# Norms inside the last pass of a linear attention, a new order of the routing stage, and later gathers of unused tiles

## What was changed

In the last pass of the linear attention, segments 1 to 3 get an order of their own ("closing"). The out projection of the segment before, its sums of squares and its transposes come ahead of the segment's other products; the gate's projection comes after, behind a wait for `y`. VectorE takes the statistics, scales and sums of the norms of segments 0 and 1 and the first half of segment 2 there, split into a `y` part and an `x` part; GpSimd raises to the power -0.5 instead of a root on ScalarE and a reciprocal. In the routing stage two of the last norms remain, with roots on ScalarE; the four transposes and the logits come first on TensorE and the shared SwiGLU's products behind them; two pairs of banks alternate for the transposes; `dve_tokens` precedes `dve_passed` and `dve_tiles`; the down weights of experts 8 to 15 are loaded without waiting for the token sums. In the tail, GpSimd scales the norm of the second batch's used tiles before it issues the gathers of the six unused tiles, and VectorE weighs the unused tiles two jobs later. Some buffers move, and the feed-forward's SyncE, ScalarE and TensorE start with a wait for `ffn_ready`.

```diff
+    def dve_late_stats(self, dve, chain, k, n, y_wait=None):
+        for j, tile in enumerate(self.columns(k, n)):
+            if y_wait is not None and j % 2 == 0:
+                y_wait(j // 2)
+            chain.step(dve.bn_stats(self.late_stats[k][:, j, :], tile))
         chain.wait()
...
+        for j in range(TPS):
+            chain.step(dve.bn_aggr(self.late_mean_var[k][:, j, :], self.late_stats[k][:, j, :]))
         chain.wait()
...
+        dve.tensor_scalar(self.late_spread[k][:], self.late_mean_var[k][:, :, 1], LN_EPS, None, ALU.add).then_inc(self.late_known[k], 1)
 
     def pool_power(self, pool):
         pool.memset(self.power[:], -0.5).then_inc(self.powered, 1)
 
...
+    def pool_late_scale(self, pool, k, n):
         pool.wait_ge(self.powered, 1)
...
+        pool.wait_ge(self.late_known[k], n + 1)
+        pool.tensor_tensor(self.late_scale[k][:, n, :], self.late_spread[k][:], self.power[:], ALU.pow).then_inc(self.late_root[k], 1)
+    def act_late_root(self, act, k, n):
+        act.wait_ge(self.late_known[k], n + 1)
+        act.activation(self.late_square[k][:], self.late_spread[k][:], ACT.Sqrt).then_inc(self.late_root[k], 1)
+    def dve_late_affine(self, dve, chain, k, n, by_act=False):
+        dve.wait_ge(self.late_root[k], n + 1)
+        scale = self.late_scale[k][:, n, :]
+        if by_act:
+            chain.link(dve.reciprocal(scale, self.late_square[k][:]))
+        dve.scalar_tensor_tensor(self.late_shift[k][:, n, :], self.late_mean_var[k][:, :, 0], -1.0, scale, ALU.mult, ALU.mult).then_inc(self.late_affine[k], 1)
+    def dve_add_y(self, dve, chain, n):
+        for j, xs in enumerate(self.columns("x", n)):
+            chain.step(dve.scalar_tensor_tensor(xs, self.y[:, n * TPS + j, :], self.late_scale["y"][:, n, j:j + 1], xs, ALU.mult, ALU.add))
+        chain.wait()
+    def dve_late_apply(self, dve, g):
+        for j in range(TPS // 2, TPS):
+            last = dve.tensor_scalar(self.z_x(g)[:, j, :], self.keep.x[:, g * TPS + j, :], self.late_mean_var["x"][:, j, 0:1],
+                                     self.late_scale["x"][:, g, j:j + 1], ALU.subtract, ALU.mult)
+        last.then_inc(self.z_x_dve, 1)
...
+            before = 1 if self.odd_banks is None else 2
+            if g >= before:
...
+    def pool_factor(self, pool, g, norms):
+        at = self.columns(g)
+        pool.wait_ge(norms.powered, 1)
+        pool.wait_ge(self.spread_ready, g + 1)
+        pool.tensor_tensor(self.factor[:, at], self.spread[:, at], norms.power[:], ALU.pow).then_inc(self.factor_ready, 1)
...
+                closing = last_pass and seg > 0
+                if closing:
+                    if seg == 1:
+                        pe.wait_ge(wo_done, 2 * hp + 2)
+                    out_projection(pe, t - 1, 2 * t)
+                    for a in range(2):
+                        pe.wait_ge(state_sb, states(t - 1, seg - 1, a, n_states(seg - 1)))
+                    pe.wait_ge(squares_sb, 2 * t)
+                    output.pe_sums(pe, seg - 1, bank[6:8])
                 for b in range(2):
-                    if not (first and seg <= 1):
+                    if closing:
+                        pe.wait_ge(acc_sb, 2 * t - 1 + b)
...
+                if closing:
+                    output.pe_turn(pe, seg - 1, bank[6:8])
                 for a in range(2):
+                    if closing:
+                        break
...
-                if not start:
+                if closing:
+                    pe.wait_ge(output.y_ready, 2 * seg)
+                    for a in range(2):
+                        project("g", a, bank[6 + a], seg).then_inc(g_mm, 1)
+                elif not start:
...
+                closing = last and seg > 0
+                if closing:
+                    output.act_take(act, seg - 1, bank[6:8])
                 for a in range(2):
+                    if closing:
+                        break
...
+                if closing:
+                    for a in range(2):
+                        act.wait_ge(g_mm, 2 * t + 1 + a)
+                        act.wait_ge(g_sb, 2 * t - 1 + a)
+                        act.activation(th[:, a, :], bank[6 + a][:], ACT.Tanh, scale=0.5).then_inc(th_sb, 1)
+                    if seg >= 2:
+                        after.act_late_apply(act, seg - 2)
...
+                if last and seg >= 2:
+                    after.dve_late_affine(dve, norms_chain, "y", seg - 2)
+                    after.dve_add_y(dve, norms_chain, seg - 2)
...
+                closing = last and seg > 0
+                if closing:
+                    accumulate(dve, t - 1, seg - 1)
+                    output.dve_spread(dve, seg - 1, bank[6:8])
+                    if seg >= 2:
+                        after.dve_late_stats(dve, norms_chain, "x", seg - 2)
+                    after.dve_late_stats(dve, norms_chain, "y", seg - 1, lambda half: dve.wait_ge(output.y_ready, 2 * seg - 1 + half))
...
+                if closing:
+                    if seg >= 2:
+                        after.dve_late_affine(dve, norms_chain, "x", seg - 2)
...
-                    output.dve_factor(dve, seg - 1, bank[2:4])
+                if closing:
                     if seg == SEGS - 1:
                         gate_last(dve, chain, t)
-                    else:
-                        after.dve_round(dve, norms_chain, seg - 1, lambda half: dve.wait_ge(output.y_ready, 2 * seg - 1 + half), split=False)
+                    if seg == SEGS - 1:
+                        after.dve_late_affine(dve, norms_chain, "y", seg - 1)
+                        after.dve_add_y(dve, norms_chain, seg - 1)
...
-            for seg in range(SEGS - last):
+            for seg in range(SEGS):
+                if last and seg:
+                    output.pool_factor(pool, seg - 1, after)
+                    if seg >= 2:
+                        after.pool_late_scale(pool, "x", seg - 2)
+                    after.pool_late_scale(pool, "y", seg - 1)
+                    if seg == SEGS - 1:
+                        break
...
                 work.sp_load(sp, expert_down, 0, 4)
                 work.sp_load(sp, expert_down, 4, 8)
-                sp.wait_ge(router.tokens_mm, 1)
-                work.sp_load(sp, expert_down, 8, 10)
-                work.sp_load(sp, expert_down, 12, 14)
-                sp.wait_ge(router.tokens_mm, 2)
-                work.sp_load(sp, expert_down, 10, 12)
-                work.sp_load(sp, expert_down, 14, 16)
+                work.sp_load(sp, expert_down, 8, 12)
+                work.sp_load(sp, expert_down, 12, 16)
                 work.sp_store(sp)
 
             @block.gpsimd
             def _(pool):
-                norms.pool_power(pool)
+                norms.pool_late_scale(pool, "x", L - 1)
                 router.pool_constants(pool)
-                net.pool_low(pool, 0)
-                norms.pool_late_scale(pool, L - 1)
-                net.pool_low(pool, 1)
-                net.pool_low(pool, 2)
-                norms.pool_late_scale(pool, L)
-                norms.pool_late_scale(pool, L + 1)
+                for j in range(J):
+                    net.pool_low(pool, j)
                 pool.wait_ge(stored, SEGS * DMA)
                 pool.wait_ge(router.slot_token_ready, 1)
                 work.pool_gather(pool)
...
             def _(dve):
                 chain = Chain(dve, own)
 
-                def gate_and_low():
-                    router.dve_gate(dve)
-                    norms.dve_low(dve, 0)
-                norms.dve_late_round(dve, chain, L - 1, lambda half: dve.wait_ge(output.y_ready, 2 * L - 1 + half), gate_and_low)
-                norms.dve_late_round(dve, chain, L, lambda half: dve.wait_ge(output.y_ready, 2 * L + half + 1), lambda: norms.dve_low(dve, 1))
-                norms.dve_late_round(dve, chain, L + 1, None, lambda: None)
+                norms.dve_late_stats(dve, chain, "x", L - 1)
+                norms.dve_late_stats(dve, chain, "y", L, lambda half: dve.wait_ge(output.y_ready, 2 * L + half + 1))
+                norms.dve_late_affine(dve, chain, "x", L - 1)
+                router.dve_gate(dve)
+                norms.dve_low(dve, 0)
+                norms.dve_late_affine(dve, chain, "y", L, by_act=True)
+                norms.dve_add_y(dve, chain, L)
+                norms.dve_late_stats(dve, chain, "x", L)
+                norms.dve_low(dve, 1)
+                norms.dve_late_affine(dve, chain, "x", L, by_act=True)
+                norms.dve_late_apply(dve, L)
                 norms.dve_low(dve, 2)
                 norms.dve_low(dve, 3)
-                net.dve_product(dve, *STEPS[0])
                 router.dve_score(dve)
                 router.dve_shift(dve, chain)
-                net.dve_product(dve, *STEPS[1])
                 dve.wait_ge(net.up_lo, 2 * J)
                 router.dve_choose(dve, chain, 0)
+                net.dve_product(dve, *STEPS[0])
                 router.dve_choose(dve, chain, 1)
```

(139 more changed lines are left out.)

66 lines of the change are left out of this document (22 added, 44 removed).

## The computation

```python
x = L0_attn_hidden_states
x = x + _layernorm(_L0_attn_ref(_layernorm(x)))   # lightning attention: 16 heads of 128, decay, RMS norm, sigmoid gate, out projection
x = x + _layernorm(_L0_ffn_ref(_layernorm(x)))    # 16 experts, top 2 by softmax, inner 176, plus a shared SwiGLU of inner 352
x = x + _layernorm(_L1_attn_ref(_layernorm(x)))   # windows of 32 with step 16, 16 heads of 16, 2 KV groups
x = x + _layernorm(_L1_ffn_ref(_layernorm(x)))    # SwiGLU of inner 1024

def _L0_ffn_ref(...):
    scores = softmax(x @ gate_w.T)
    topk_w, topk_idx = top_k(scores, 2)
    y = sum over the two experts of topk_w * (silu(g) * u) @ w_down[e]
    return y + swiglu(x @ shared_gate_up) @ shared_down
...
```

## Baseline

| | |
|---|---|
| median of three runs | 1160.29 us (1159.36 to 1163.28) |
| the profiled execution | 1168.62 us, span 1166.8 us |
| TensorE matmul busy | 1116.0 us, 96% of the span |
| VectorE busy | 740.3 us, 63% |
| ScalarE busy | 528.4 us, 45% |
| GpSimd busy | 246.6 us, 21% |
| TensorE mean granted clock | 0.97 of full speed |
| chain that ended last | PE 10%, issue 1%, POOL 1%, then under 1% |

### Its profile

The page is one execution under the profiler, slowest core; times in us unless marked ns, Lnnn a source line. Parts: engine busy times, 40 slices in busy tenths (PEclk is TensorE's granted clock), DMA queues, the critical chain, the costliest instruction groups (busy, mean ns, idle before and its releaser), DMA issues. The chain is left out here.

```text
span 1166.8 us, 20270 instructions
## 1 busy us (share of the span) xinstructions
PE 1116.0 (96%) x7188; PEld 960.0 (82%) x7188; DVE 740.3 (63%) x1581; ACT 528.4 (45%) x978; POOL 246.6 (21%) x284
## 2 busy tenths in 40 slices
PE   8999999999999999999999998889998779899997
PEld 6998988988989899899889997755556568778897
DVE  6665665666756757747657577745554766686656
ACT  5675344344434443443443554535552366544322
POOL 1112111111111111111111102123334536323211
PEclk9999999999999999999999999799998958999999
DMA  4001001001001001001000004633333224000001
GB/s 154 10 1 37 10 1 37 9 0 36 9 0 36 9 0 38 7 0 45 0 0 1 1 2 145 214 87 105 101 96 102 74 67 146 1 1 1 19 19 37
DMA packets 28002, 48.28 MB, mean 41 GB/s; under 512 B 4803, under 2 KB 18083, under 8 KB 26787
## 3 DMA queue, kind: packets, MB, share of 16 engines
q1 hardware_dynamic: 24002, 37.62, 9.9%
q0 software_dynamic: 3456, 9.44, 3.1%
q10 hardware_dynamic: 480, 0.40, 0.1%
HBM read 35.65 MB, written 9.44 MB: 39 GB/s over the span
## 5 line engine op out<-in xcount | busy, mean ns | idle before, releaser
L823 POOL TENSOR_TENSOR linear_out_row<-linear_out_row,lin_sq 128x512 f32<-128x512 f32 x62 | 88.6, 1429 | 566.2 <-ACT lin_sq L703 563.4
L43 PE MATMUL lin_bank<-keep_xT_hi,lin_w_hi 128*128 128x512 f32 x382 | 153.4, 401 | 0.0
L778 DVE TENSOR_TENSOR lin_st<-lin_bank,lin_mask 128x512 f32<-128x512 f32 x64 | 44.3, 691 | 169.7 <-PE lin_bank L587 169.6
L44 PE MATMUL lin_bank<-keep_xT_lo,lin_w_hi 128*128 128x512 f32 x382 | 150.8, 395 | 0.0
L45 PE MATMUL lin_bank<-keep_xT_hi,lin_w_lo 128*128 128x512 f32 x382 | 150.6, 394 | 0.0
L699 ACT ACTIVATE lin_o<-lin_bank 128x512 f32<-128x512 f32 x64 | 38.3, 598 | 184.9 <-PE lin_bank L618 184.9
L614 PE MATMUL lin_bank<-lin_st,lin_v 128*128 128x128 f32 x512 | 94.0, 275 | 0.0
L618 PE MATMUL lin_bank<-lin_qd,lin_state 128*128 128x128 f32 x448 | 87.2, 276 | 0.0
L45 PEld LDWEIGHTS lin_bank<-keep_xT_hi,lin_w_lo 128*128 128x128 f32 x382 | 71.9, 188 | 17.1
L44 PEld LDWEIGHTS lin_bank<-keep_xT_lo,lin_w_hi 128*128 128x128 f32 x382 | 71.9, 188 | 14.3
L43 PEld LDWEIGHTS lin_bank<-keep_xT_hi,lin_w_hi 128*128 128x128 f32 x382 | 71.9, 188 | 14.2
(11 more groups left out here) (418 smaller groups left out, 2839.2 us busy)
## 6 DMA issues: line engine op xcount, KB each, us to landing
lin_raw<-in_wp SPq DMA_DIRECT2D x7, 1024.0 KB, 4.7
experts_up_expert_up<-in_wgu SPq DMA_DIRECT2D x16, 352.0 KB, 7.5
sorted_y<-shared_loaded SPq DMA_DIRECT2D x40, 128.0 KB
lin_raw_out<-in_wop SPq DMA_DIRECT2D x8, 256.0 KB, 2.7
tokens_x<-linear_out_row SPq DMA_DIRECT2D x4, 512.0 KB, 8.4
linear_out_row<-in_ffn_up SPq DMA_DIRECT2D x2, 1024.0 KB, 5.8
tail_q<-tail_qT SPq DMA_DIRECT2D x28, 64.0 KB, 2.0
keep_x<-in_x SPq DMA_DIRECT2D x3, 512.0 KB, 7.2
```

Of the source, the lines that this page charges most:

```text
L43: nc.tensor.matmul(out, lh, rh, start=first, stop=False, skip_group_check=skip)
L44: nc.tensor.matmul(out, lh, rl, start=False, stop=False, skip_group_check=skip)
L778: dve.tensor_tensor(C4(st[:, a, :]), C4(bank[2 + a][:]), mask[:, a:a + 1, :].broadcast_to([P, TPS, P]), ALU.mult).then_inc(st_sb, 1)
L823: pool.tensor_tensor(part, part, sq[:, a, :], ALU.add).then_inc(squares_sb, 1)
```

## Timing with the edit

Run time went down by 0.5%.

The kernel takes 1154.78 us (five runs, 1152.65 to 1155.56) against 1160.29 us before (1158.87 to 1164.89): a ratio of 0.995 with a 95% interval of 0.9927 to 0.9972, that is 5.5 us less, or 3 to 8.5 us. The profiled span is 1153.2 us against 1166.8 us.

The account below looks back on a forecast made before the run. It took TensorE as busy throughout the last pass, and serial norms on VectorE, ScalarE and GpSimd as setting the routing stage's time. Terms -7 - 3.5 + 1.5 = -9 us gave 1151.3 us, between 1143 and 1160.

Parts of the forecast that it names:

- The routing stage, forecast at 7 us: Routing stage: one of three norm rounds, about 7.5 us each, leaves the serial chain, taking 7 us off.
- three listed waits: TensorE's routing waits of 3.0, 2.5 and 3.0 us, 8.5 us in all, said to limit the gain, plus lower-clock cost.
- the cost of the lower clock: Routing stage: TensorE's clock drops to 0.57 near 735 us; its cost added to the possible gain, without a figure.
- The gathered tokens: Routing stage: a 3.0 us wait of TensorE, counted within the 8.5 us it could turn into time.
- The tail, forecast at 3.5 us: Tail: ScalarE waits 4.0 us for a scale GpSimd makes between gather issues; scale first takes off 3.5 us.
- The last pass, forecast at +1.5 us: Linear attention's last pass: moved norms cost VectorE about 7.5 us; new waits can hold TensorE up, adding 1.5 us.
- the stall of 5 us a segment: Last pass: three closing segments each stall TensorE about 5 us, routing gains at most 7 us: 1164.8 us; slower, chance 0.13.

## Review

### Why the prediction was right on direction and range, and where its terms missed

The kernel became 5.5 us faster, 1160.29 to 1154.78 us, where 9 us had been forecast within a range that holds the result; the interval of the measured gain, 3 to 8.5 us, leaves 9 us out. The main cause is the shorter serial chain of norms in the routing stage: it took 22.6 us of VectorE's time line before and takes 12.8 us after, TensorE's idle time in the stage fell from 9.4 to 3.4 us, and the stage from 58.85 to 52.77 us. With 6.62 us of idle statistics put into that chain the kernel took 1160.37 us, as long as before the change (ratio 1.0003, 0.9988 to 1.0018). Two smaller parts came on top, loads that no longer run beside the gather and a scale moved ahead of gathers, near 2.5 and 2.2 us when taken away one at a time; a longer last pass, a later feed-forward and the new order on TensorE took part of it all back.

**The routing stage, forecast at 7 us: near in size, not in what each wait was owed to.** The reason given was that the norms set when the last segment is turned, and that TensorE can gain only what it waits, 8.5 us in three listed waits. It gained 6.1 us in the stage, and the idle statistics above show that the norms do set its time. But the three waits did not all hang on them. The 3.0 us for the shared SwiGLU's weights went because TensorE takes the logits first, and it waits 2.2 us for the router's weights instead. The 2.5 us for the last normalised tiles are what the shorter chain removed outright, down to 0.8 us in two waits. The 3.0 us for the gathered tokens are the next point.

The forecast named the cost of the lower clock without a figure, and only for the routing; it gave no price to what comes behind a wait. Before, TensorE waited 3.0 us for the gathered tokens, its clock in the next 5 us was 0.66, and the experts took 110.46 us at a mean of 0.98; after, it does not wait, the clock is 1.00 and they take 108.83 us. These 1.6 us belong to the same wait. The Trainium skill (TensorE: Matmul & The Clock Gate, HAM oscillation — how this bites in real kernels) tells of a matmul kernel in which the wait for a transfer between groups of matmuls sent the engine back to half rate, so that each next group started at the low clock; the 0.66 right behind the wait here agrees.

**The gathered tokens: credited to the wrong part.** The 3.0 us were counted as a fruit of the shorter chain alone, and the loads of the down weights had no term. With those loads put back behind the token sums, and the norms left as in the change, 1.5 us of the wait came back, the experts fell to the clock of 0.98 and the kernel took 1157.25 us, 2.5 us more. GpSimd issued the gathers as early as in the full change (45.7 and 46.1 us into the stage), but they took 6.7 us to land and not 2.8 us. So the loads, which run ahead of the gather now, are worth a good part of the total. The intervals of the two kernels, 0.9927 to 0.9972 and 0.9958 to 0.9988, overlap a little; that the stages show 1.0 us more in the routing and 1.65 us more in the experts is what supports the figure.

**The tail, forecast at 3.5 us: the step that failed was the reading of a row.** A wait of ScalarE of 4.0 us for GpSimd's shift was taken for the second batch's, which the change moves. The timeline puts it at 918 us, where the first batch is normalised: the line serves both batches, and the change does not touch that one. At the second batch, at 942 us, that trace shows no wait for GpSimd at all, as ScalarE had stood idle for 3.87 us at 926 to 930 us and came there late. These are the two rows of the kernel before, and then the first batch's row when the old order of the tail ran again in the changed kernel:

```profile
918.19 1.09 ACT L2224 ACTIVATE window_turn_z<-keep_x,tail_used_shift_x,tail_used_scale_x 128x256 f32<-128x256 f32 x2 [4.03 <-POOL tail_used_shift_x L2213]
...
942.42 2.06 ACT L2224 ACTIVATE window_turn_z<-keep_x,tail_used_shift_x,tail_used_scale_x 128x256 f32<-128x256 f32 x4
...
906.61 1.09 ACT L2285 ACTIVATE window_turn_z<-keep_x,tail_used_shift_x,tail_used_scale_x 128x256 f32<-128x256 f32 x2 [1.19 <-POOL tail_used_shift_x L2274]
```

So the 4.0 us were not only of the other batch: the same wait was 1.19 us in another execution of the old order, and 1.19 us with the new order too. The part of the change that acts on the tail gave 2.5 us alone on the kernel before (1158.12 us, ratio 0.998, 0.9963 to 0.9998), and putting the old order back in the kernel after cost 2.2 us (1157.02 us, ratio 0.9974, 0.9961 to 0.9988, which overlaps a little with the 0.9927 to 0.9972 of the whole change). What the part removes is a wait of 2.0 us of ScalarE for the second batch's shift, which is 0.3 us in the new order. So the mechanism, gathers ahead of a scale in GpSimd's order, was right; its size was taken from another wait, and that it came out near is luck.

**The last pass, forecast at +1.5 us: right in kind, 2.15 us in size.** It grew from 85.80 to 87.95 us, and it is within 0.3 us of that in all four kernels that have this part of the change. The out projection now stands ahead of the value products and waits for the gate, where the trace shows TensorE waiting twice, 1.0 us in all and 0.7 us at most; the stall of 5 us a segment, the way to a slower kernel, did not happen. VectorE's busy time there rose by 7.6 us, 56.90 to 64.54 us, with little harm to TensorE.

**Not foreseen:** the last eight jobs and the feed-forward are 1.1 us longer together (41.30 to 42.04 and 140.82 to 141.21 us). Of this, 0.73 us is one gap: in all four kernels with the whole routing part TensorE waits 2.39 us and not 1.66 us before the feed-forward's first product. ScalarE, which casts the weights for it, waits there 3.44 us for the first write of GpSimd, the one that raises `ffn_ready`; before, it began 0.6 us ahead of that write. So the trace names the new wait for `ffn_ready`, but no run took it away to show it, and the rest of the 1.1 us is not explained.

The forecast's terms were 7, 3.5 and -1.5 us. Measured, it is 6.1 + 1.6 by stages for routing and experts, 2.2 to 2.5 by runs for the tail, and by stages -2.15 for the last pass and -1.1 for the end: 6.7 to 7.0 us, where the runs of the whole change give 5.5 (3 to 8.5). The difference of 13.6 us between the two profiles is not all the change's: 7.9 us of it lie in the tail's head, which took 52.73 us in the profile before, 44.86 us after, and 45.05 us when the old order ran again in the changed kernel.

### What to carry to other kernels

Work moved out of a serial chain into a stage where another engine is the limit can be cheap: 7.6 us of VectorE's work cost the last pass 2.15 us here. What it is worth where it came from is bounded by the time it frees and by the waits of the limiting engine: the chain became 9.8 us shorter and the stage 6.1 us, and some of that belongs to the loads. Of each listed wait ask which part of the change removes it, as another order can also put a new wait in its place. A wait before a long stage costs its own length and, through TensorE's clock, some more behind it (here 1.0 us in the routing and 1.65 us of slower experts). Before a row of waits is priced, look in the timeline for which instance of the line it is; and where one profile is slower than the runs' median, look for a second profile of the same stretch before its longest stage is believed.

### What was not expected of the hardware

The low clock in the routing did not go away with the idle time. This is the window of TensorE's low clock in the kernel after:

```profile
727.05:744.10 17.05, 16.00 (x66) 15.02 (x66) 10.40 (x26) 8.58 (x18) 3.89 (x6) 0.50 1.04 390
```

TensorE's records, whose ends are modelled, show it busy for 16.00 of 17.05 us at 0.50, which is 1.2 GHz, with transposes, logits and then the shared SwiGLU's first products. Ahead of the fall it had waited 2.2 us and done logits and transposes; it rose among the shared SwiGLU's products. Before the change, with 9.4 us of idle time in the stage against 3.4 us, it spent about as long at the low clock, in two stretches of 3.50 and 13.70 us:

```profile
722.00:725.50 3.50, 3.50 (x10) 2.74 (x9) 1.64 (x3) 0.53 (x3) 3.50 (x4) 0.51 1.03 360
735.70:749.40 13.70, 12.92 (x55) 11.52 (x54) 8.18 (x22) 6.90 (x12) 1.01 (x1) 0.50 0.73 218
```

So TensorE was busy by its records and yet at the lower level, and taking idle time out of the stage did not bring the clock back here.
